# A vision tower's expert stage: norm, bias and second-layer matmuls moved to ACT's table visit, PSUM banks reassigned

## The chip, the cores and the metric

The kernel runs on one core of a Trainium2 chip. The metric is the device time of one execution in microseconds (us), lower is better. TensorE (PE), VectorE (DVE), ScalarE (ACT) and GpSimd (POOL) each run their own list of instructions in order; SyncE (SP) issues DMAs. They meet by semaphores. TensorE writes its results to PSUM, eight banks `ps[:, bank, 0:512]`.

## The reference, cut to what matters

Sixteen images are cut into 784 patches each; a tokenizer gives 64 features per patch, three copies of the tokens are joined (2352 tokens), a pair of state-space scans runs over them, and last comes a layer of eight experts. Only this last part is touched. For every token x of 64 features:

```
n      = (x - mean(x)) / sqrt(var(x) + eps)         # the norm of the expert layer
logits = n @ router.T ;  e = the two largest of softmax(logits), made to sum to 1 -> combine[token, 8]
y      = sum over 8 experts of combine[:, e] * (gelu(n @ w1[e] + b1[e]) @ w2[e] + b2[e])
out    = x + n + y
```

The sum of the token, its norm and the experts is what the kernel stores; the term with b2 is computed as combine @ b2.

## The kernel before, in words

The tokenizer and the scans take the first 1420 us. `experts` (line 1090 on) then works in units of 294 tokens of a pair of images; the two images lie in the two halves of the 128 partitions. There are 8 pairs with 8 units each. Two units make a **couple**; there are 32, four to one turn of a hardware loop (`Fori` over the pairs). One couple has eight **steps**: four pairs of experts for its first unit, four for its second. A step is one `first` on TensorE (two matmuls in two row groups into one of two pairs of banks), one `gelu` of 588 columns on ACT (line 1353), one `scale` on DVE that multiplies by the routing weights (line 1475) and one `second` on TensorE that adds into the output bank `BO` (line 1280). `first` runs three steps ahead of the scale.

Between these steps the lists, written out by hand, prepare later couples. For couple c + 3: `centre` (matmul that takes the mean off, one shared bank `BV`, line 1228), `keep_centred` (DVE's copy to `cen`, line 1394), `square` on ACT (line 1323), `variance` (matmul, again bank `BV`, line 1236), `keep_variance` (ACT copies the first unit's variance so that the bank comes free, line 1329). For couple c + 2: `logits` (line 1246, bank `BT`), `shift`, `choose` and `route` on DVE, which end in `comb`, the routing weights. For couple c + 1: `turn` (three transposes of `comb` into bank `BT`, line 1255) and `spread`, which is DVE's copy to `comb_t` (line 1462), SyncE's store to `comb_d` and SyncE's eight loads `cb`, each broadcasting four rows over the partitions (lines 1156 and 1161). A `second` of a unit's first step is preceded by the bias matmul from `comb_t` (line 1276).

At the end of a couple ACT makes its **visit** to another function table: a table load (line 1378), `exponent` for the routing, two logarithms of the variance (lines 1334, 1336), one `norm` exponential (line 1342), and a table load back ahead of the next gelu. GpSimd then multiplies `cen` by the result to get `xn` and adds `hx` to get `res` (lines 1200, 1205).

SyncE's body for couple c is: `spread(c + 1)`, that is wait for `comb_t`, store, wait for its landing, eight loads; then the two `hx` loads of couple c + 4 into the buffers of couple c (line 1172); then the two stores of the finished units (line 1175). It can't issue the `hx` loads before the eight `cb` loads are issued, and these not before `comb_t` is there.

The functions of the diff, and the lists that call them:

Of the kernel before, what the change touches and what calls it, by code (L numbers as in the profile page):

```python
# [14 lines left out]
D = 64  # L15
# [6 lines left out]
NE = 8  # L22
# [29 lines left out]
    ("router", 128, 2 * NE), ("ew1", 128, 4 * 128), ("eb1", 128, 4), ("ew2", 128, 4 * D), ("eb2", 32, 4 * D),  # L52
# [9 lines left out]
def vit_tower(nc, x, wpack, out):  # L62
    with ExitStack() as top:
# [9 lines left out]
        comb_d = nc.dram_tensor("comb_d", (2, 4 * NE, CK), F32, kind="Internal").ap()  # L73
# [1016 lines left out]
def experts(nc, ps, sem, w, w3, h2_d, comb_d, out, v_eps):  # L1090
# [12 lines left out]
    with ExitStack() as ctx:  # L1103
        def sb(name, shape, dt=F32):
# [4 lines left out]
        comb_t = [sb(f"comb_t{k}", [4 * NE, CK]) for k in range(2)]  # L1109
        cb = [[sb(f"cb{k}_{s}", [128, 2, CK]) for s in range(STEPS)] for k in range(2)]  # L1110
        sq, osb = ([sb(f"{n}{k}", [128, CK]) for k in range(2)] for n in ("sqe", "oute"))
        var0 = sb("var0", [128, CK])
# [3 lines left out]
        comb = sb("comb", [TT, 2 * G * NE])  # L1116
# [4 lines left out]
        per_unit = dict(c_mm=1, sq=1, cen=1, v_mm=1, xn=1, res=1, h_mm=NQE, hid=NQE, scaled=NQE, l2_mm=NQE,  # L1121
                        o_done=1)
        per_couple = dict(var0=1, ln=2, rs=1, lg_mm=1, mx=1, shift=1, e=1, choose=CHOOSE, route=ROUTE,
                          tr_mm=1, comb_t=1)
# [19 lines left out]
        BV, BO, BT, BH = 0, 1, 2, 4  # L1144
# [40 lines left out]
        def _(pool):  # L1185
# [9 lines left out]
            def normalize(m, k, cpl):  # L1195
                pool.wait_ge(S["h_mm"], unit("h_mm", m - NCK, NQE))
                pool.wait_ge(S["res"], unit("res", m - NCK, 1))
                pool.wait_ge(S["cen"], unit("cen", m, 1))
# [23 lines left out]
        def _(pe):  # L1222
            def centre(m, k, loads, cpl):
                pe.wait_ge(hx_in[k // 2], 32 * loads)
                if k % 2 == 0:
                    pe.wait_ge(S["ln"], couple("ln", cpl - 1, 2))
                pe.wait_ge(S["cen"], unit("cen", m, 0))
                nc.tensor.matmul(ps[:, BV, 0:CK], w("cen"), hx[k][:, :], start=True, stop=True).then_inc(S["c_mm"], 1)  # L1228

            def variance(m, k, cpl):  # L1230
                if k % 2 == 0:
                    pe.wait_ge(S["cen"], unit("cen", m, 2))
                else:
                    pe.wait_ge(S["var0"], couple("var0", cpl, 1))
                pe.wait_ge(S["sq"], unit("sq", m, 1))
                nc.tensor.matmul(ps[:, BV, 0:CK], w("avg"), sq[k % 2][:, :], start=True, stop=True)\  # L1236
                    .then_inc(S["v_mm"], 1)

            def logits(m, k, cpl):

                pe.wait_ge(S["xn"], unit("xn", m, 2))
                pe.wait_ge(S["comb_t"], couple("comb_t", cpl - 1, 1))
                for u in range(2):
                    for t in range(NTT):
                        at = NE * (4 * t + 2 * u)
                        mm = nc.tensor.matmul(ps[0:TT, BT, at:at + 2 * NE], xn[k + u][:, TT * t:TT * t + TT],  # L1246
                                              w("router"), start=True, stop=True)
                mm.then_inc(S["lg_mm"], 1)

            def turn(cpl, read):  # L1250

                pe.wait_ge(S["shift"], couple("shift", read, 1))
                pe.wait_ge(S["route"], couple("route", cpl, ROUTE))
                for t in range(NTT):
                    mm = nc.tensor.transpose(ps[0:4 * NE, BT, TT * t:TT * t + TT],  # L1255
                                             comb[:, 4 * NE * t:4 * NE * t + 4 * NE], w("ident"))
                mm.then_inc(S["tr_mm"], 1)

# [11 lines left out]
            def second(n, j, s, c):  # L1270

                q, u = s % NQE, s // NQE
                if q == 0:
                    pe.wait_ge(S["o_done"], unit("o_done", n, u))
                    pe.wait_ge(S["comb_t"], couple("comb_t", c, 1))
                    nc.tensor.matmul(ps[:, BO, 0:CK], w3("eb2", 2)[:, u, :], comb_t[j % 2][:, :],  # L1276
                                     start=True, stop=False)
                pe.wait_ge(S["scaled"], unit("scaled", n, s + 1))
                for im in range(2):
                    mm = nc.tensor.matmul(ps[64 * im:64 * im + 64, BO, 0:CK], w3("ew2", 4)[:, q, :],  # L1280
# [4 lines left out]
            for c in range(3):  # L1285
                if c == 2:
                    turn(0, 0)
                if c > 0:
                    logits(2 * c - 2, 2 * c - 2, c - 1)
                for u in range(2):  # L1290
                    centre(2 * c + u, 2 * c + u, 1, c)
                for u in range(2):
                    variance(2 * c + u, 2 * c + u, c)
# [3 lines left out]
            with pe.Fori(0, PAIRS) as i:  # L1297
                for j in range(COUPLES):
                    c = i * COUPLES + j
                    n = i * NCK + 2 * j  # L1300
                    k6 = 2 * j + 6
                    for s in range(STEPS):
                        if s > 0:
                            first(n, j, s + 2)
                            second(n, j, s - 1, c)
                        if s == 0:
                            turn(c + 1, c + 1)
                        if s == 1:
                            logits(n + 4, (2 * j + 4) % NCK, c + 2)
                        if s in (2, 3):  # L1310
                            u = s - 2
                            centre(n + 6 + u, (k6 + u) % NCK, i + k6 // NCK + 1, c + 3)
                        if s in (4, 5):
                            variance(n + 2 + s, s - 4, c + 3)
                    first(n, j, STEPS + 2)
                    second(n, j, STEPS - 1, c)

        @block.scalar
        def _(act):
            def square(m, k):  # L1320
                act.wait_ge(S["v_mm"], unit("v_mm", m - 1, 0))
                act.wait_ge(S["cen"], unit("cen", m, 1))
                nc.scalar.activation(sq[k % 2][:, :], cen[k % 4][:, :], ACT.Square).then_inc(S["sq"], 1)

            def keep_variance(m, cpl):

                act.wait_ge(S["ln"], couple("ln", cpl, 0))
                act.wait_ge(S["v_mm"], unit("v_mm", m, 1))
                nc.scalar.activation(var0[:, :], ps[:, BV, 0:CK], ACT.Copy).then_inc(S["var0"], 1)

            def log_variance(m, cpl):
                act.wait_ge(S["rs"], couple("rs", cpl, 0))
                act.wait_ge(S["var0"], couple("var0", cpl, 1))
                nc.scalar.activation(lnv[:, 0, :], var0[:, :], ACT.Ln, bias=v_eps).then_inc(S["ln"], 1)  # L1334
                act.wait_ge(S["v_mm"], unit("v_mm", m, 2))
                nc.scalar.activation(lnv[:, 1, :], ps[:, BV, 0:CK], ACT.Ln, bias=v_eps).then_inc(S["ln"], 1)  # L1336

            def norm(m, cpl):

                act.wait_ge(S["xn"], unit("xn", m, 0))  # L1340
                act.wait_ge(S["ln"], couple("ln", cpl, 2))
# [16 lines left out]
            for c in range(3):  # L1358
                square(2 * c, 2 * c)
                square(2 * c + 1, 2 * c + 1)  # L1360
                keep_variance(2 * c, c)
                if c > 0:
                    exponent(c - 1)
                log_variance(2 * c, c)
# [20 lines left out]
        def _(dve):  # L1385
# [5 lines left out]
            def keep_centred(m, k):  # L1391
                dve.wait_ge(S["xn"], unit("xn", m - 4, 1))
                dve.wait_ge(S["c_mm"], unit("c_mm", m, 1))
                nc.vector.tensor_copy(cen[k % 4][:, :], ps[:, BV, 0:CK]).then_inc(S["cen"], 1)

            def shift(cpl):

                lg = ps[0:TT, BT, 0:2 * G * NE].rearrange("p (g e) -> p g e", e=NE)
# [41 lines left out]
            def route(cpl):  # L1440
# [12 lines left out]
                dst = comb[:, :].rearrange("p (a e im) -> p a im e", e=NE, im=2)  # L1453
# [4 lines left out]
            def spread(cpl, b, writes):  # L1458
# [3 lines left out]
                nc.vector.tensor_copy(comb_t[b][:, :], ps[0:4 * NE, BT, 0:CK]).then_inc(S["comb_t"], 1)  # L1462

            def finish(n, k, stores):
# [3 lines left out]
                nc.vector.tensor_tensor(osb[k % 2][:, :], ps[:, BO, 0:CK], res[k][:, :], ALU.add)\  # L1468
# [8 lines left out]

            dve.wait_ge(ready, 1)
            for c in range(3):
                if c == 2:  # L1480
                    route(0)
                    spread(0, 0, 1)
                if c > 0:
                    shift(c - 1)
                    for part in range(5):
                        choose(c - 1, part)
                keep_centred(2 * c, 2 * c)
                keep_centred(2 * c + 1, 2 * c + 1)
            route(1)
# [123 lines left out]
```

## Time and profile before

| | |
|---|---|
| median of 3 runs | 2070.78 us (2068.21 to 2081.85) |
| profiled execution, its span | 2064.89 us, 2063.1 us |
| TensorE busy over the span | 1558.6 us (76%) |
| DVE, ACT, POOL busy | 1438.1, 1369.1, 1015.7 us |
| the experts' loop | from about 1467 us to the end |
| cb loads: size, issue to landing | 294.0 KB, 5.2 us |
| hx loads | 147.0 KB, 4.9 us |

The busy times are of the whole program; in the experts' loop TensorE is busy for nine tenths of the time. A row of a timeline has the start, the duration and in brackets the idle time of the engine ahead of it with what ended it. Rows of matmuls are pipelined, so the distance from one start to the next says more than the duration. A row of busy time by stretch has the stretch, its length, the busy time and number of instructions of PE, weight loads, DVE, ACT and POOL, then the granted TensorE clock as a share of full speed, the DMA share and GB/s. A row of a DMA has the size of one and the median time from issue to landing.

### The profile page before, as it was taken

What the parts mean: (1) busy time and instruction counts of PE and PEld (TensorE: products, weight loads), DVE (VectorE), ACT (ScalarE), POOL (GpSimd) and SP (SyncE); (2) the same over time, 40 slices, a digit from 0 to 9 for tenths busy, and PEclk for the clock granted to TensorE, in tenths of its full rate; (3) what the DMA queues carried; (4) which work ended last, traced back from release to release, by engine and by line L of the source; (5) the groups of instructions that cost most, each with busy time, mean ns of one, the idle gap of its engine ahead of it and who ended that gap; (6) DMA issues with size and microseconds to landing.
All of it is one profiled execution on the core that took longest, in us unless ns stands there. A gap on an engine that the chain in (4) does not pass through costs nothing. (4 is left out here: it accounts for less than half of the span.)

```text
span 2063.1 us, 28840 instructions
## 1 busy us (share of the span) xinstructions
PE 1558.6 (76%) x7185; PEld 585.1 (28%) x7185; DVE 1438.1 (70%) x2196; ACT 1369.1 (66%) x1812; POOL 1015.7 (49%) x696
## 2 busy tenths in 40 slices
PE   6777437777777777776777777774889899889988
PEld 3333112222222222222222222222333333333433
DVE  3343128988898889888988898881466666666566
ACT  3667357776787778777877787771466656666566
POOL 2221138677877787777777877672122112221121
PEclk9999658899999899998999999896799999999999
DMA  4221169999999999999999999992445545445445
GB/s 152 78 78 58 43 152 216 242 241 243 241 245 237 242 240 247 237 247 237 246 236 249 235 246 234 249 239 76 144 150 170 174 164 174 151 164 178 156 149 172
DMA packets 131390, 393.67 MB, mean 191 GB/s; under 512 B 18657, under 2 KB 47873, under 8 KB 131073
## 3 DMA queue, kind: packets, MB, share of 16 engines
q10 hardware_dynamic: 37440, 209.28, 43.6%
q1 hardware_dynamic: 93888, 183.81, 30.0%
q14 instruction: 52, 0.42, 0.1%
q8 instruction: 10, 0.16, 0.0%
HBM read 329.26 MB, written 43.23 MB: 181 GB/s over the span
## 5 line engine op out<-in xcount | busy, mean ns | idle before, releaser
L718 POOL TENSOR_TENSOR cps<-dap,bcs 128x785 f32<-128x785 f32 x256 | 474.7, 1860 | 238.7 <-ACT dap L897 238.7
L1067 DVE TENSOR_TENSOR_SCAN ps<-dap,ps 128x786 f32<-128x786 f32 x256 | 458.9, 1793 | 55.1 <-ACT dap L894 55.0
L814 PE MATMUL ps<-chs,wsb 128*64 128x512 f32 (+1 forms) x1024 | 450.1, 568 | 60.8 <-ACT yall L962 59.3
L820 PE MATMUL ps<-cps,wdel 128*64 128x512 f32 (+1 forms) x1040 | 457.5, 569 | 2.7 <-ACT yall L962 2.7
L894 ACT ACTIVATE dap<-dts,aneg 128x786 f32<-128x786 f32 x257 | 242.8, 945 | 101.7 <-DVE dele L1077 89.7
L751 PE MATMUL ps<-stack,selbc 96*128 96x512 bf16 (+1 forms) x516 | 141.2, 357 | 223.0 <-DVE chs L1082 214.6
L1200 POOL TENSOR_TENSOR xn<-cene,rse 128x294 f32<-128x294 f32 x68 | 50.5, 763 | 509.2 <-ACT rse L1342 509.2
L897 ACT ACTIVATE dap<-dts,aneg 128x786 f32<-128x786 f32 x257 | 241.5, 940 | 58.8 <-POOL cps L718 58.8
L1353 ACT ACTIVATE hid<-ps,wsb 128x588 f32<-128x588 f32 x257 | 188.6, 746 | 136.8 <-PE ps L1266 136.3
L1047 DVE TENSOR_TENSOR ps<-ps,bcs 128x786 f32<-128x786 f32 x257 | 247.6, 963 | 37.9 <-PE ps L751 36.7
L1082 DVE TENSOR_TENSOR chs<-ps,bcs 128x785 f32<-128x785 f32 x256 | 247.7, 968 | 0.0
L1266 PE MATMUL ps<-xn,wsb 64*128 64x294 f32 x1036 | 202.6, 469 | 44.5 <-ACT hid L1353 44.5
L1475 DVE TENSOR_TENSOR hsc<-cb,hid 128x588 f32<-128x588 f32 x257 | 199.1, 775 | 41.9 <-ACT hid L1353 38.7
L814 PEld LDWEIGHTS ps<-chs,wsb 128*64 128x64 f32 x1024 | 129.4, 147 | 327.0 <-issue 234.0
L1280 PE MATMUL ps<-hsc,wsb 128*64 128x294 f32 x1024 | 186.0, 442 | 0.0
L751 PEld LDWEIGHTS ps<-stack,selbc 96*128 96x128 bf16 x516 | 32.9, 98 | 376.9 <-DVE chs L1082 300.4
L820 PEld LDWEIGHTS ps<-cps,wdel 128*64 128x64 f32 x1040 | 131.9, 147 | 7.3 <-issue 6.9
L1266 PEld LDWEIGHTS ps<-xn,wsb 64*128 64x128 f32 x1036 | 80.0, 189 | 136.2 <-ACT hid L1353 89.8
L962 ACT ACTIVATE yall<-ps 32x785 f32<-32x785 f32 x132 | 108.1, 819 | 10.5 <-PE ps L820 7.3
L166 POOL TENSOR_TENSOR xsq<-xin 96x1568 f32<-96x1568 f32 x16 | 45.4, 2857 | 133.1 <-DMA xin<-x_dram 133.1
L791 PE MATMUL ps<-xc,wsb 64*128 64x274 f32 (+1 forms) x272 | 78.5, 660 | 35.6 <-ACT bcs L945 27.1
L807 PE MATMUL ps<-fin,wsb 128*64 128x392 f32 x408 | 98.2, 615 | 9.0 <-issue 9.0
(172 smaller groups left out, 2446.2 us busy)
## 6 DMA issues: line engine op xcount, KB each, us to landing
dts<-dts_d ACTq DMA_DIRECT2D x260, 786.0 KB, 10.6
cb<-comb_d SPq DMA_DIRECT2D x264, 294.0 KB, 5.2
stack<-parts SPq DMA_DIRECT2D x204, 98.2 KB, 10.5
dts_d<-dtsb SPq DMA_DIRECT2D x17, 786.0 KB, 10.9
hx<-h_d SPq DMA_DIRECT2D x72, 147.0 KB, 4.9
h_d<-osb SPq DMA_DIRECT2D x102, 98.0 KB, 14.5
xin<-x_dram SPq DMA_DIRECT2D x16, 588.0 KB, 5.5
out_dram<-oute SPq DMA_DIRECT2D x64, 147.0 KB, 3.0
```

What stands on the lines that cost most here:

```text
L718: tt(cp[t % 8][:, :], dap[k][:, 1, 0:TC], bcs[par][:, d, 1, 0:TC], ALU.mult)\
L814: return nc.tensor.matmul(ps[0:64, BY + a, 0:size], lhs, ch[t % 2][:, at:at + size], start=(t % NJ == 0), stop=(t % NJ == NJ - 1))
L820: return nc.tensor.matmul(ps[64:128, BY + a, 0:size], wdel[t // QJ % 2][:, 64 * j:64 * j + 64], cp[t % 8][:, at:at + size], start=(j == 0) ...
L894: nc.scalar.activation(dap[k][:, 0, :], dts[t % 4][:, 0, :], ACT.Exp, scale=aneg[:, t:t + 1])\
L897: nc.scalar.activation(dap[k][:, 1, :], dts[t % 4][:, 1, :], ACT.Exp, scale=aneg[:, t:t + 1])\
L1047: nc.vector.tensor_tensor(x, x, bcs[par][:, t // NJ, 0, :], ALU.mult).then_inc(T["dbx"], 1)
L1067: nc.vector.tensor_tensor_scan(x, dap[k][:, 0, :], x, 0.0, ALU.mult, ALU.add)\
L1082: nc.vector.tensor_tensor(ch[k][:, :], x[:, 0:TC], bcs[par][:, d, 1, 0:TC], ALU.mult)\
L1266: mm = nc.tensor.matmul(ps[:, BH + 2 * (s % 2) + im, 0:CK], w3("ew1", 4)[rows, q, :], xn[k][rows, :], start=True, stop=True)
L1280: mm = nc.tensor.matmul(ps[64 * im:64 * im + 64, BO, 0:CK], w3("ew2", 4)[:, q, :], scaled[s % 4][:, im, :], start=False, stop=(q == NQE - 1))
L1353: nc.scalar.activation(hid[s % 4][:, :, :], ps[:, b:b + 2, 0:CK], ACT.Gelu, bias=w("eb1")[:, q:q + 1]).then_inc(S["hid"], 1)
L1475: nc.vector.tensor_tensor(scaled[g % 4][:, :, :], cb[b][g % STEPS][:, :, :], hid[g % 4][:, :, :], ALU.mult)\
```

## The change

PSUM: `BV` becomes two banks (0, 1) and `BO` two banks (2, 3), one for each unit of the couple; `BT` goes. The logits go into bank `BV`, the transposes into bank `BV + 1`.

- `centre` works on both units of a couple at once, from `hx` of couple **c + 4**, and stands at the end of the body behind `second(n, 7)`; it was at steps 2 and 3, for couple c + 3.
- `squares` on ACT reads the centred values from PSUM, at step 1. `variance` makes both units at step 5; `keep_variance` goes; `log_variance` is one instruction over both banks and stands first in the visit.
- `bias` is a function of its own: the biases of both units, from rows 0 to 31 and 32 to 63 of `comb_t`, at the end of the body. `comb`, `comb_t` and `comb_d` are padded to 64 rows for it.
- `turn` moves from step 0 to step 2, `logits` from 1 to 3; on DVE `spread` moves from behind scale 0 to behind scale 3, `shift` to step 4, the parts of `choose` spread over steps 4 to 7; `finish` of the second unit, `keep_centred` and `route` come ahead of the next couple's scale 0.
- `first(n, j, STEPS + 2)`, which waits for the first gelu after the visit, becomes the last thing of the body.
- SyncE's list is the same but for the row offset in `comb_d`.

```diff
-        BV, BO, BT, BH = 0, 1, 2, 4
+        BV, BO, BH = 0, 2, 4
...
-                    at = 2 * NE * (s // NQE) + 4 * (s % NQE)
+                    at = 32 * (s // NQE) + 4 * (s % NQE)
...
+            def centre(j, loads, cpl):
+                pe.wait_ge(hx_in[j], 32 * loads)
+                pe.wait_ge(S["ln"], couple("ln", cpl - 1, 1))
+                for u in range(2):
+                    nc.tensor.matmul(ps[:, BV + u, 0:CK], w("cen"), hx[2 * j + u][:, :], start=True, stop=True)\
+                        .then_inc(S["c_mm"], 1)
+
+            def variance(cpl):
+                pe.wait_ge(S["cen"], couple("cen", cpl, 2))
+                pe.wait_ge(S["shift"], couple("shift", cpl - 1, 1))
+                pe.wait_ge(S["comb_t"], couple("comb_t", cpl - 2, 1))
+                for u in range(2):
+                    pe.wait_ge(S["sq"], couple("sq", cpl, u + 1))
+                    mm = nc.tensor.matmul(ps[:, BV + u, 0:CK], w("avg"), sq[u][:, :], start=True, stop=True)
+                mm.then_inc(S["v_mm"], 1)
...
+            def bias(n, b, cpl):
+                pe.wait_ge(S["comb_t"], couple("comb_t", cpl, 1))
+                pe.wait_ge(S["o_done"], unit("o_done", n, 0))
+                for u in range(2):
+                    rows = slice(32 * u, 32 * u + 32)
+                    nc.tensor.matmul(ps[:, BO + u, 0:CK], w("eb2")[rows, :], comb_t[b][rows, :],
+                                     start=True, stop=False)
...
-                    k6 = 2 * j + 6
-                    for s in range(STEPS):
-                        if s > 0:
-                            first(n, j, s + 2)
-                            second(n, j, s - 1, c)
-                        if s == 0:
-                            turn(c + 1, c + 1)
-                        if s == 1:
+                    for s in range(1, STEPS):
+                        first(n, j, s + 2)
+                        second(n, s - 1)
+                        if s == 2:
+                            turn(c + 1)
+                        if s == 3:
                             logits(n + 4, (2 * j + 4) % NCK, c + 2)
-                        if s in (2, 3):
-                            u = s - 2
-                            centre(n + 6 + u, (k6 + u) % NCK, i + k6 // NCK + 1, c + 3)
-                        if s in (4, 5):
-                            variance(n + 2 + s, s - 4, c + 3)
+                        if s == 5:
+                            variance(c + 3)
+                    second(n, STEPS - 1)
+                    centre(j, i + 2, c + 4)
+                    bias(n + 2, (j + 1) % 2, c + 1)
                     first(n, j, STEPS + 2)
-                    second(n, j, STEPS - 1, c)
...
+            def squares(cpl):
+                for u in range(2):
+                    act.wait_ge(S["v_mm"], couple("v_mm", cpl - 1, 1))
+                    act.wait_ge(S["cen"], couple("cen", cpl, u + 1))
+                    nc.scalar.activation(sq[u][:, :], ps[:, BV + u, 0:CK], ACT.Square).then_inc(S["sq"], 1)
+
+            def log_variance(cpl):
                 act.wait_ge(S["rs"], couple("rs", cpl, 0))
-                act.wait_ge(S["var0"], couple("var0", cpl, 1))
-                nc.scalar.activation(lnv[:, 0, :], var0[:, :], ACT.Ln, bias=v_eps).then_inc(S["ln"], 1)
-                act.wait_ge(S["v_mm"], unit("v_mm", m, 2))
-                nc.scalar.activation(lnv[:, 1, :], ps[:, BV, 0:CK], ACT.Ln, bias=v_eps).then_inc(S["ln"], 1)
+                act.wait_ge(S["v_mm"], couple("v_mm", cpl, 1))
+                nc.scalar.activation(lnv[:, :, :], ps[:, BV:BV + 2, 0:CK], ACT.Ln, bias=v_eps).then_inc(S["ln"], 1)
...
-                        if s == 4:
-                            square(n + 6, 2 * j + 6)
-                        if s == 5:
-                            square(n + 7, 2 * j + 7)
-                        if s == 6:
-                            keep_variance(n + 6, c + 3)
+                        if s == 1:
+                            squares(c + 3)
                     nc.scalar.preload_act_table_set("natural_log_exp_and_others")
+                    log_variance(c + 3)
                     exponent(c + 2)
-                    log_variance(n + 6, c + 3)
                     norm(n + 6, c + 3)
...
-                    for g in range(STEPS):
-                        if g > 0:
-                            scale(n, g, j % 2, i * 2 + (j // 2 + 1))
-                        if g == 0:
+                    for g in range(1, STEPS):
+                        scale(n, g, j % 2, i * 2 + (j // 2 + 1))
+                        if g == 3:
                             spread(c + 1, (j + 1) % 2, i * 2 + ((j + 1) // 2 + 1))
-                        if g == 1:
+                        if g == 4:
                             shift(c + 2)
-                        if g in (2, 3):
-                            keep_centred(n + 4 + g, 2 * j + 4 + g)
-                        if g == 4:
+                            choose(c + 2, 0)
+                        if g == 5:
                             finish(n, 2 * j, i * COUPLES + (j + 1))
-                            choose(c + 2, 0)
-                        if g in (5, 6):
-                            choose(c + 2, 2 * g - 9)
-                            choose(c + 2, 2 * g - 8)
+                            choose(c + 2, 1)
+                        if g == 6:
+                            choose(c + 2, 2)
+                            choose(c + 2, 3)
+                        if g == 7:
+                            choose(c + 2, 4)
+                    finish(n + 1, 2 * j + 1, i * COUPLES + (j + 1))
+                    keep_centred(c + 4, j % 2)
                     route(c + 2)
                     scale(n, STEPS, (j + 1) % 2, i * 2 + ((j + 1) // 2 + 1))
-                    finish(n + 1, 2 * j + 1, i * COUPLES + (j + 1))
```

## Rows read from the trace of the kernel before

**Rows 1.** The chain of waits in order of time: start us, us, what; ACT's table load.

```profile
1553.25 1.28 ACT L1378
...
1645.60 1.28 ACT L1378
...
1663.40 1.28 ACT L1378
...
1999.49 1.28 ACT L1378
```

**Rows 2.** Timeline of TensorE in one couple: start, us, line, operation [idle <-releaser].

```profile
1644.02 0.77 PE L1266 MATMUL ps<-xn,wsb 64*128 64x294 f32 x4
...
1650.85 0.77 PE L1266 MATMUL ps<-xn,wsb 64*128 64x294 f32 x4 [1.35 <-ACT hid L1353]
...
1652.19 0.43 PE L1255 MATMUL ps<-wsb,comb 98*32 98x98 f32 x3
...
1652.55 0.77 PE L1266 MATMUL ps<-xn,wsb 64*128 64x294 f32 x4
...
1653.24 0.76 PE L1276 MATMUL ps<-comb_t,wsb 32*128 32x294 f32 x2
...
1654.58 1.21 PE L1246 MATMUL ps<-wsb,xn 128*98 128x16 f32 x12
...
1657.06 0.76 PE L1228 MATMUL ps<-hx,wsb 128*128 128x294 f32 x2
...
1657.75 0.77 PE L1266 MATMUL ps<-xn,wsb 64*128 64x294 f32 x4
```

**Rows 3.** Timeline of DVE in the same couple.

```profile
1648.52 0.25 DVE L1446 TENSOR_TENSOR r_num<-r_both,r_e 98x96 f32<-98x96 f32 x1
...
1649.35 0.38 DVE L1455 TENSOR_TENSOR comb<-r_num,r_rden 98x96 f32<-98x96 f32 x1
...
1652.75 0.45 DVE L1462 COPY comb_t<-ps 32x294 f32<-32x294 f32 x1
...
1657.86 0.47 DVE L1394 COPY cene<-ps 128x294 f32<-128x294 f32 x1 [0.63 <-PE ps L1228]
...
1658.24 0.76 DVE L1475 TENSOR_TENSOR hsc<-cb,hid 128x588 f32<-128x588 f32 x1
```

**Rows 4.** Timeline of SyncE's DMA issues in the same couple.

```profile
1653.39 0.37 SPq L1156 DMA_DIRECT2D comb_d<-comb_t  x1
...
1660.29 1.14 SPq L1172 DMA_DIRECT2D hx<-h_d  x2
```

**Rows 5.** DMA landings, us: that couple's second hx; all hx; output stores.

```profile
hx<-h_d SPq DMA_DIRECT2D x1, 147.0 KB, 5.1
...
DMA to landing us min/median/max: 4.6/4.9/6.4
...
out_dram<-oute SPq DMA_DIRECT2D x64, 147.0 KB, 3.0
```

**Rows 6.** Timeline around one end of the loop, DVE and TensorE.

```profile
1616.85 0.45 DVE L1462 COPY comb_t<-ps 32x294 f32<-32x294 f32 x1 [3.03 <-issue]
1617.45 1.18 PE L1246 MATMUL ps<-wsb,xn 128*98 128x16 f32 x12 [1.75 <-DVE comb_t L1462]
```

**Rows 7.** Busy time by stretch: a regular one, and one loop's end.

```profile
1628.00:1685.00 57.00, 52.94 (x295) 22.52 (x291) 38.83 (x99) 37.63 (x57) 11.22 (x13) 1.00 0.50 168
1618.00:1620.00 2.00, 2.00 (x16) 1.03 (x15) 0.85 (x3) 0.62 (x1) 0.00 (x0) 0.87 0.07 19
1620.00:1622.00 2.00, 2.00 (x6) 0.94 (x6) 0.77 (x2) 0.13 (x1) 0.00 (x0) 0.50 0.82 239
1622.00:1624.00 2.00, 2.00 (x10) 0.56 (x8) 0.81 (x2) 1.20 (x2) 0.00 (x0) 0.78 1.00 335
```

**Rows 8.** Timeline: TensorE's first centring, and its first matmul released by a gelu.

```profile
1426.89 1.32 PE L1228 MATMUL ps<-hx,wsb 128*128 128x294 f32 x2 [7.05 <-DMA hx<-h_d]
...
1466.76 0.77 PE L1266 MATMUL ps<-xn,wsb 64*128 64x294 f32 x4 [1.18 <-ACT hid L1353]
```

More of the change, by code:

```diff
@@ L1108, in experts @@
         cen = [sb(f"cene{k}", [128, CK]) for k in range(4)]
-        comb_t = [sb(f"comb_t{k}", [4 * NE, CK]) for k in range(2)]
+        comb_t = [sb(f"comb_t{k}", [64, CK]) for k in range(2)]
         cb = [[sb(f"cb{k}_{s}", [128, 2, CK]) for s in range(STEPS)] for k in range(2)]
         sq, osb = ([sb(f"{n}{k}", [128, CK]) for k in range(2)] for n in ("sqe", "oute"))
-        var0 = sb("var0", [128, CK])
         lnv, rs = sb("lnve", [128, 2, CK]), sb("rse", [128, 2, CK])
@@ L1120, in experts @@
         CHOOSE, ROUTE = 10, 4
[L1121 to L1124, printed above, removed]
+        per_unit = dict(xn=1, res=1, h_mm=NQE, hid=NQE, scaled=NQE, l2_mm=NQE, o_done=1)
+        per_couple = dict(c_mm=2, cen=2, sq=2, v_mm=1, ln=1, rs=1, lg_mm=1, mx=1, shift=1, e=1, choose=CHOOSE,
+                          route=ROUTE, tr_mm=1, comb_t=1, v_free=1)
         S = {n: sem("e_" + n) for n in {**per_unit, **per_couple}}
@@ L1197, in normalize @@
                 pool.wait_ge(S["res"], unit("res", m - NCK, 1))
-                pool.wait_ge(S["cen"], unit("cen", m, 1))
+                pool.wait_ge(S["cen"], couple("cen", cpl, 2))
                 pool.wait_ge(S["rs"], couple("rs", cpl, 1))
@@ L1222, in _ @@
         def _(pe):
[L1223 to L1237, printed above, removed]
+            def centre(j, loads, cpl):
[12 more added lines that the diff above has]
+                mm.then_inc(S["v_mm"], 1)
             def logits(m, k, cpl):
                 pe.wait_ge(S["xn"], unit("xn", m, 2))
-                pe.wait_ge(S["comb_t"], couple("comb_t", cpl - 1, 1))
+                pe.wait_ge(S["cen"], couple("cen", cpl + 1, 1))
+                pe.wait_ge(S["sq"], couple("sq", cpl + 1, 1))
                 for u in range(2):
@@ L1268, in first, with second @@
                 mm.then_inc(S["h_mm"], 1)
-            def second(n, j, s, c):
+            def second(n, s):
                 q, u = s % NQE, s // NQE
[L1273 to L1277, printed above, removed]
                 pe.wait_ge(S["scaled"], unit("scaled", n, s + 1))
                 for im in range(2):
-                    mm = nc.tensor.matmul(ps[64 * im:64 * im + 64, BO, 0:CK], w3("ew2", 4)[:, q, :],
+                    mm = nc.tensor.matmul(ps[64 * im:64 * im + 64, BO + u, 0:CK], w3("ew2", 4)[:, q, :],
                                           scaled[s % 4][:, im, :], start=False, stop=(q == NQE - 1))
@@ L1284, in _ @@
             pe.wait_ge(ready, 1)
[L1285 to L1293, printed above, removed]
+            centre(0, 1, 0)
+            variance(0)
+            centre(1, 1, 1)
+            logits(0, 0, 0)
+            variance(1)
+            centre(2, 1, 2)
+            turn(0)
+            logits(2, 2, 1)
+            variance(2)
+            centre(3, 1, 3)
+            bias(0, 0, 0)
             first(0, 0, 0)
@@ L1338, in norm @@
             def norm(m, cpl):
                 act.wait_ge(S["xn"], unit("xn", m, 0))
-                act.wait_ge(S["ln"], couple("ln", cpl, 2))
+                act.wait_ge(S["ln"], couple("ln", cpl, 1))
                 nc.scalar.activation(rs[:, :, :], lnv[:, :, :], ACT.Exp, scale=-0.5).then_inc(S["rs"], 1)
@@ L1389, in _, with keep_centred @@
             tt, v = nc.vector.tensor_tensor, nc.vector
[L1391 to L1394, printed above, removed]
+            def keep_centred(cpl, par):
+                dve.wait_ge(S["xn"], unit("xn", cpl * 2 - 4, 2))
+                for u in range(2):
+                    dve.wait_ge(S["c_mm"], couple("c_mm", cpl, u + 1))
+                    v.tensor_copy(cen[2 * par + u][:, :], ps[:, BV + u, 0:CK]).then_inc(S["cen"], 1)
             def shift(cpl):
-                lg = ps[0:TT, BT, 0:2 * G * NE].rearrange("p (g e) -> p g e", e=NE)
+                lg = ps[0:TT, BV, 0:2 * G * NE].rearrange("p (g e) -> p g e", e=NE)
                 dve.wait_ge(S["lg_mm"], couple("lg_mm", cpl, 1))
@@ L1476, in scale @@
                     .then_inc(S["scaled"], 1)
+            nc.vector.memset(comb[:, :, 2 * NE:4 * NE], 0.0)
             dve.wait_ge(ready, 1)
-            for c in range(3):
-                if c == 2:
-                    route(0)
+            keep_centred(0, 0)
+            keep_centred(1, 1)
+            for c in range(2):
+                if c == 1:
                     spread(0, 0, 1)
[L1483 to L1489, printed above, removed]
+                shift(c)
+                for part in range(5):
+                    choose(c, part)
+                keep_centred(c + 2, c % 2)
+                route(c)
             scale(0, 0, 0, 1)
@@ L1581, in pack_weights @@
     put("ew2", f("w2").reshape(4, 2, D, D).transpose(2, 1, 0, 3).reshape(128, 4, D))
-    eb2 = np.zeros((2, NE, 2, 2, 2, D), np.float32)
-    for u in range(2):
-        for im in range(2):
-            eb2[u, :, im, u, im] = f("b2")
+    eb2 = np.zeros((2, 2, NE, 2, 2, D), np.float32)
+    for im in range(2):
+        eb2[:, 0, :, im, im] = f("b2")
     put("eb2", eb2)
```

39 lines of the change are left out of this document (15 added, 24 removed).

## The prediction

> **What bounds the kernel now.** The page comes first: the span is 2063.1 us and the profiled execution took 2064.9, so 1.8 lies around the span; the median of the three runs shown is 2070.8, 5.9 above the profiled one. All sums below are made against the profiled execution and carried over to the median at the end. Only the last 600 us, the experts, are touched.
>
> Second, the chain of waits in order of time gives the rhythm. The first table load of ACT's visit comes once per couple: 17.80 us between neighbours, 446.24 us over 24 couples, so 18.59 on average [rows 1]. The difference, 4 x 0.79 = 3.2 us, falls once in four couples, at the loop's end.
>
> Third, the timeline of one couple (write F for a pair of `first` matmuls, S for `second`, numbered by step). TensorE's starts follow each other without a gap, except for one idle of 1.35 us in which F waits for the first gelu after ACT's visit [rows 2]. So a regular couple is 17.80 - 1.35 = 16.45 us of TensorE work. Its pieces, start to start: F 0.69 (1652.55 to 1653.24), the transposes of `turn` 0.36, S 1.34 - 0.69 = 0.65, a bias 1.34 - 0.65 = 0.69, one centring 0.69 [rows 2]. TensorE is the bound, with a small bubble at the visit.
>
> **The change on TensorE alone.** One thing gets cheaper: the two biases run in two row groups. The two matmuls of an F do so already and take 0.69 together, as much as one centring, so I take 0.69 for both biases, a saving of 0.69; bounds are 0 (no overlap) and 0.69. New work per couple: 15.76. The idle of 1.35 goes: S7, two centrings and the biases now stand ahead of the F that waits for the gelu. On ACT the copy of the variance goes and two logarithms become one; on DVE nothing gets shorter. Both engines idle more than these take, so this is priced at nothing. If nothing new waited, a couple would cost about 16.3.
>
> **The change in what waits.** Here is the term that decides. Before, couple c's body centred couple c+3, whose `hx` was loaded in the preceding turn of SyncE's loop, with time to spare (landed at 1666.1, as worked out below; the centring that needs it comes at 1657.06 + 17.80 = 1674.9). Now the body of c centres c+4 at its end, and that wait (`hx_in[j]` at 32(i+2)) is met only by the loads that SyncE issues in this same body. SyncE issues them behind the eight `cb` loads, and these behind `comb_t` of c+1. The change also moves the transposes that make `comb_t` from s = 0 to s = 2, and DVE's copy behind `scale` 3. So a loop closes: centring, route, transposes, SyncE, `hx`, centring. Call X the start of the first centring.
>
> From X to the transposes: TensorE alone needs two centrings 1.38, biases 0.69, F2, F3, S0, F4, S1 = 3 x 0.69 + 2 x 0.65 = 3.37, together 5.44. DVE is slower. Its first copy starts 0.80 after a centring's start (1657.06 to 1657.86), the second at 0.69 + 0.80 = 1.49 [rows 2, 3]; the next operation starts 0.38 after a copy's start, so `route` begins near X + 1.9, its last operation 0.83 later, and `scale` 0 near X + 3.1, done by 3.9 [rows 3]. S0 then starts near X + 4.0 in place of 3.45; F4, S1: the transposes start at X + 6.0.
>
> From the transposes to `comb_t`: 1652.19 to 1652.75 + 0.45 = 1653.20, so 1.0 [rows 2, 3]. DVE has finished `scale` 3 by then (X + 6.0), so it does not add.
>
> From `comb_t` to `hx`: the store of `comb_d` at 1653.39, the eight `cb` loads, the `hx` issues from 1660.29; two issues last 1.14 together, so the second starts 0.57 to 0.8 after the first, near 1661.0, and it landed 5.1 later, at 1666.1 [rows 4, 5]. That is 12.9 after `comb_t`. Bounds: `hx` landings go from 4.6 to 6.4 [rows 5], so 12.4 to 14.2. `comb_d` has twice the rows now, two tenths of a us at most.
>
> The turn of the loop is 6.0 + 1.0 + 12.9 = **19.9 us**. What TensorE can do between the transposes and the centring is 15.76 - 5.44 = 10.3 us, against 13.9 to wait: a new idle of 3.6. ACT's visit is covered by it: from its first table load to the F that it releases is 5.25 us [rows 1, 2]; F7 starts 4.3 after the transposes, gelu 7 ends some 1.6 after that (1644.02 to 1645.60), so the release is at 11.2, before 13.9.
>
> The loop's end stays. DVE idles 3.03 us there with no releaser [rows 6]. The gap now comes behind `scale` 0 and ahead of `scale` 1, which S1 needs ahead of the transposes, so it lies on the loop: scale 1 would have waited 0.3 for nothing, I take 2.7, or 0.7 per couple. Average 20.6 against 18.59: +2.0, times 32 couples = **+64**.
>
> The prologue: three serial rounds at the lower clock, from 1426.89 to 1466.76 [rows 8]. With two banks the second variance no longer waits for a copy and centring of the next couple is hidden. No row shows the new order; bounds 0 and -10 (a quarter of 39.9), I take **-4**.
>
> The clock: in regular couples the granted clock is 1.00, that is 2.4 GHz, with one idle of 1.35. Around the loop's end a second idle of 1.75 follows that one [rows 6], and then the clock falls: 0.87, 0.50, 0.78 over three stretches of 2 us [rows 7], 1.2 GHz in the middle. That loses 2 x (0.13 + 0.50 + 0.22) = 1.7 us of full-speed work. Six of the seven loop ends I looked at show such a fall. The new idle of 3.6 in every couple is longer than these two together (3.1). If the fall comes behind X it delays the transposes by 1.7 less the 0.56 that TensorE has to spare behind DVE (6.0 - 5.44): 1.2 per couple. If it comes after the transposes it is hidden in the idle: 0. So the bounds are 0 and 1.7 per couple; I take 1.2 because the falls seen begin within some 2.5 us of the idle's end: 32 x 1.2 = **+38**.
>
> Sum: 64 - 4 + 38 = +98, so 2163 profiled and 2169 as a median.
>
> A rule that speaks the other way: the Trainium skill, DMA: Bandwidth & Descriptors, Anatomy of one DMA, puts a transfer at some 2.0 us plus its bytes over 436 GB/s, which makes an estimate of 2.3 us for one `hx` load. The trace disagrees at this place (5.1, behind eight `cb` loads). By the page the turn would be 2.8 us shorter, 17.1, and the time near 2044.
>
> **Rivals.**
>
> A. The forecast above: 0.52, 2150 to 2190.
>
> B. The same loop, the clock not falling or only where it is hidden: +60, 2131, within 2115 to 2145. For: a single idle never brought a fall here, in any regular couple. Against: the new one is almost three times as long. 0.31.
>
> C. `hx` lands sooner, since stores of the same size do so in 3.0 [rows 5]. Then 2.1 us less: 17.8 + 0.7 = 18.5 a couple, no difference, and with -4 the median is near 2064. Against: nothing in the change takes the `cb` loads from ahead of it. 0.06.
>
> D. Faster: centring never waits. It decides at 10.3 us from the transposes to landed `hx` in place of 13.9; a chain of about 12 breaks even. A couple is then 16.3 + 0.7 = 17.0, -1.6 x 32 = -51 and -4: 2016. It asks that SyncE's issues or the landings be 3.6 us shorter, and the shortest landing seen gives 0.5. The same holds if I misread which load the wait is for. 0.05.
>
> E. Worse: the bigger `comb_d`, biases that don't overlap, more collision of the two `hx` loads with the store of `oute`: a turn of 21.5 with the clock low. 2195 to 2240. 0.06.
>
> **How the numbers follow.** The likeliest case is A: 2169. Against 8 in 10, the range must leave out C, D and part of E: 2112 to 2192 holds B, A but for a little, and nothing of C. Within 1% is what a measurement of this kernel can't tell from no change (20.7 us). Faster is D and a trace of C: 0.05; the same is most of C and a little of B's lower end: 0.05; slower 0.90.
>
> **What would show it.** In the timeline of a regular couple: TensorE idle some 3.6 us ahead of the first centring, released by the `hx` DMA; the visit's table loads 20 to 21 us apart, 2.7 to 3 more once in four; ACT idle behind its visit; F no longer waiting for the gelu; a half clock behind each idle. Wrong would be: centring without a wait (D), a wait under 2 us (C), clock 1.00 throughout (B), or two biases at 1.38. What would sink it all is a `cb` train that drains much faster with its start placed elsewhere.

## The result, and the profile after

The changed kernel takes 2212.1 us, the median of four runs (2204.9 to 2215.1), against 2074.4 for the kernel before (four runs, 2068.2 to 2081.9). The ratio is 1.066, with a 95% interval of 1.063 to 1.070: 138 us slower. The profiled execution has a span of 2207.6 us against 2063.1, so 144.5 more. The forecast was slower by 98 us, 2169, with a range up to 2192. The direction and the wait that the forecast named held; the price of the lower clock did not, and the time lies above the range.

The page of the changed kernel: the span, the busy time by engine, TensorE's granted clock in 40 slices (tenths of full speed), the chain that ended last by engine, and its largest lines.

```profile
span 2207.6 us, 28655 instructions
...
PE 1624.9 (74%) x7193; PEld 635.4 (29%) x7193; DVE 1431.4 (65%) x2199; ACT 1350.1 (61%) x1742; POOL 998.4 (45%) x696
...
PEclk9889668988988899989998889768778788787787
...
PE 14%; DMA 10%; SPq 8%; issue 2%; DVE 1%; ACT 0%; DVEq 0%; ACTq 0%
DMA hx<-h_d 7%; SPq L1159 7%; PE ps L1275 5%; PE ps L1225 4%; DMA comb_d<-comb_t 3%; PE ps L1284 3%; PE ps L1265 2%; SPq L1170 1%; DVE comb_t L1453 1%; PE ps L1256 1%; PE ps L1234 0%; PE ps L1245 0%; ACT lnve L1332 0%; SPq L1169 0%; DVE hsc L1466 0%
```

Two things are new. The chain passes through DMAs and SyncE's issues, 18% of the span, where before both were at 0%. And the clock in the last third stands at 7 and 8 tenths. TensorE's busy time is 66 us longer, though it has fewer biases to run one after another: the same work at a lower clock.

One turn of the chain of waits of the changed kernel (start us, us, what):

```profile
1699.65 0.47 DVE comb_t L1453
1700.13 2.04 DMA comb_d<-comb_t
1702.19 0.53 SPq L1159
...
1706.65 0.76 SPq L1159
1707.67 0.45 SPq L1170
1708.36 5.18 DMA hx<-h_d
1713.54 0.12 issue
1713.66 2.32 PE ps L1225 x4
1715.98 1.28 PE ps L1265 x4
1717.26 2.26 PE ps L1275 x8
1719.52 1.18 PE ps L1284 x4
1720.70 1.28 PE ps L1275 x4
1721.98 1.13 PE ps L1284 x4
1723.11 0.39 PE ps L1256 x3
1723.59 0.47 DVE comb_t L1453
```

In the names of the prediction, F is a pair of `first` matmuls and S a `second`. This is the loop that it drew: `comb_t`, the store of `comb_d`, eight `cb` issues, the `hx` load, the centring (line 1225), biases (1265), F2, F3, S0, F4, S1, the transposes (1256), `comb_t`. One turn here is 1723.59 - 1699.65 = 23.94 us. It has two legs: from the end of `comb_t` (1700.12) to the centring (1713.66) 13.5 us, and from there to the end of the next `comb_t` (1724.06) 10.4. It is one of the longer turns: they go from 22.1 to 24.5 us, 23.3 on average.

The centring in the timeline of TensorE, and the waits of TensorE for `hx` between 1480 and 2180 us (us in total, times, longest):

```profile
1713.66 2.32 PE L1225 MATMUL ps<-hx,wsb 128*128 128x294 f32 x4 [4.61 <-DMA hx<-h_d]
```

```profile
PE ps L1225 <- DMA hx<-h_d: 136.0, 31, 5.2
```

31 waits with 4.4 us each; 3.6 was forecast. Before, TensorE idled 1.35 us for a gelu once per couple [rows 2], and the centring waited for no DMA. F2 follows the biases here with no idle for a gelu: the bubble that the change was to fill is filled, and a larger one stands next to it.

Busy time by stretch of the changed kernel around this turn, columns as in [rows 7]:

```profile
1708.00:1712.00 4.00, 1.05 (x8) 0.32 (x6) 0.47 (x1) 2.38 (x3) 2.76 (x4) 1.00 1.00 377
1712.00:1714.00 2.00, 0.34 (x1) 0.35 (x2) 0.00 (x0) 0.00 (x0) 0.00 (x0) 0.67 0.69 242
1714.00:1718.00 4.00, 4.00 (x12) 1.99 (x13) 2.35 (x7) 0.83 (x2) 0.00 (x0) 0.50 0.00 0
1718.00:1722.00 4.00, 4.00 (x18) 1.42 (x16) 2.40 (x4) 1.50 (x2) 0.00 (x0) 0.50 0.00 0
1722.00:1724.00 2.00, 2.00 (x11) 0.73 (x11) 0.41 (x2) 0.75 (x1) 0.00 (x0) 0.77 0.00 0
1724.00:1731.00 7.00, 7.00 (x46) 3.49 (x44) 5.14 (x16) 4.42 (x7) 0.00 (x0) 1.00 0.52 161
```

The granted clock falls from 1.00 (2.4 GHz) before the idle is over and stands at 0.50 (1.2 GHz) for all but the last us of the centring leg, with TensorE busy throughout. By the shares of these rows the half clock lasts 10.2 us in all (1.3 + 4 + 4 + 0.9), some 9.3 of them with TensorE at work. At the loop's end before, such a fall was over in some 3.4 us [rows 7]. In stretches of 1 us over the whole loop, 24 of the first 31 falls of the changed kernel last 10.2 us and seven 6.8; together that is 294 us at 1.2 GHz, against 24 in the kernel before.

### The profile page after: what moved, and what is told of

It reads as the page before. It is cut to its first block and busy times, and to the rows that moved or that the text cites. A ratio compares the mean times of both kernels' runs of the same rounds, so it can differ in the third digit from the quotient of the medians.

```text
span 2207.6 us, 28655 instructions
## 1 busy us (share of the span) xinstructions
PE 1624.9 (74%) x7193; PEld 635.4 (29%) x7193; DVE 1431.4 (65%) x2199; ACT 1350.1 (61%) x1742; POOL 998.4 (45%) x696
## 5 line engine op out<-in xcount | busy, mean ns | idle before, releaser
L1047 DVE TENSOR_TENSOR ps<-ps,bcs 128x786 f32<-128x786 f32 x257 | 247.3, 962 | 41.1 <-PE ps L751 39.9
L1275 PE MATMUL ps<-xn,wsb 64*128 64x294 f32 x1036 | 238.0, 557 | 0.0
L1466 DVE TENSOR_TENSOR hsc<-cb,hid 128x588 f32<-128x588 f32 x257 | 193.7, 766 | 39.6 <-ACT hid L1349 29.1
L1284 PE MATMUL ps<-hsc,wsb 128*64 128x294 f32 x1024 | 197.6, 479 | 0.5 <-DVE hsc L1466 0.5
L1225 PE MATMUL ps<-hx,wsb 128*128 128x294 f32 x144 | 83.3, 734 | 150.6 <-DMA hx<-h_d 147.6
L1385 DVE COPY cene<-ps 128x294 f32<-128x294 f32 x72 | 33.5, 465 | 198.8 <-PE ps L1225 198.8
L1327 ACT ACTIVATE sqe<-ps 128x294 f32<-128x294 f32 x70 | 29.1, 417 | 175.5 <-DVE cene L1385 175.5
L1275 PEld LDWEIGHTS ps<-xn,wsb 64*128 64x128 f32 x1036 | 102.1, 231 | 109.4 <-issue 72.9
```

The lines of the kernel that those rows point to most:

```text
L1047: nc.vector.tensor_tensor(x, x, bcs[par][:, t // NJ, 0, :], ALU.mult).then_inc(T["dbx"], 1)
L1275: mm = nc.tensor.matmul(ps[:, BH + 2 * (s % 2) + im, 0:CK], w3("ew1", 4)[rows, q, :], xn[k][rows, :], start=True, stop=True)
L1284: mm = nc.tensor.matmul(ps[64 * im:64 * im + 64, BO + u, 0:CK], w3("ew2", 4)[:, q, :], scaled[s % 4][:, im, :], start=False, stop=(q == NQ ...
L1466: nc.vector.tensor_tensor(scaled[g % 4][:, :, :], cb[b][g % STEPS][:, :, :], hid[g % 4][:, :, :], ALU.mult)\
```

## The experiments

Each kernel is one edit away from a kernel named. Times are medians, those of a single run are called so. The kernel before, run beside them, gave 2072.8 (loads first in either kernel, half way, five fillers), 2075.7 (DVE's loop, the rows of `comb_d`) and 2076.3 (two fillers, a single run).

### The hx loads issued first

```diff
                 for j in range(COUPLES):
-                    spread(p * COUPLES + (j + 1), ...)
                     for c in (2 * j, 2 * j + 1):
                         sp.wait_ge(S["res"], unit("res", p * NCK + c, 1))
                         sp.dma_start(hx[c][:, :], ...)
+                    spread(p * COUPLES + (j + 1), ...)
```

> The changed kernel with one edit: in SyncE's body the two hx loads are issued ahead of spread(c + 1) instead of behind its eight cb loads. Theory 1 (the wait for hx is the whole slowdown, the half clock follows from its idle): TensorE's idle of 4.6 us ahead of the centring goes, the clock stays near 1.00, TensorE is the bound with some 15.8 us of work a couple and 16.3 to 17.0 us from couple to couple in place of 23.3: 2208 - 32 x 6.5 = about 2000, between 1990 and 2025, faster than the kernel before. Rival (the moved spread, the longer comb_d or DVE's new order costs time of its own): the idle goes to another wait, and it ends between 2060 and 2150.

Measured: 2014.6 us (2008.6 to 2019.7), ratio to the kernel before 0.974 (0.971 to 0.977). Theory 1 stands: the two `hx` loads issued earlier are worth 197 us, and the change turns from 6.6% slower into 2.6% faster. The centrings in the chain of waits of this kernel:

```profile
1489.56 1.20 PE ps L1225 x4
...
1504.99 1.20 PE ps L1225 x4
...
1520.39 1.20 PE ps L1225 x4
...
1543.17 1.20 PE ps L1225 x4
...
1558.57 1.20 PE ps L1225 x4
```

A regular couple takes 15.4 us, against 17.8 before [rows 1] and 23.9 in the changed kernel. But one in four takes longer, 22.8 here and 22.5 on average over the seven loop ends. So the regular couple is better than the 16.3 that the prediction priced for this case, and the loop's end costs 7.1 us on average in place of 3.2. Ahead of the `cb` loads the `hx` loads also land sooner, in 3.1 us (median) in place of 5.0.

### Half way

```diff
                 for s in range(STEPS):
+                    if s == 4 and between:
+                        between()        # the two hx loads
                     at = 32 * (s // NQE) + 4 * (s % NQE)
```

> The changed kernel with the hx loads issued behind the fourth cb load instead of the eighth. Theory 1: the loop centring, comb_t, SyncE, hx shortens by four issues of 0.6 us = 2.4 us, and the landing by some tenths; the idle ahead of the centring falls from 4.6 to about 2; if the half clock depends on the length of that idle it mostly goes too, so 20.9 us a couple with it (2130) or about 18.5 without it (2055). Rival (hx's place in the queue doesn't matter): 2208 as before.

Measured in a single run: 2029.3 us. Less than either number; the rival, no change, is out. In the timeline of TensorE the idle ahead of the centring is down to 0.91 to 1.26 us:

```profile
1708.87 1.25 PE L1228 MATMUL ps<-hx,wsb 128*128 128x294 f32 x4 [0.91 <-DMA hx<-h_d]
...
1725.63 1.25 PE L1228 MATMUL ps<-hx,wsb 128*128 128x294 f32 x4 [1.26 <-DMA hx<-h_d]
```

A couple takes 16.4 to 16.8 here. So four issues (2.4 us) taken off the loop, and a landing in 4.2 us in place of 5.0 (medians), shorten it by 7: the idle shortens, and with it goes the half clock. In this kernel the clock falls at six of the seven loop ends, and apart from them only twice, at 1496 and 1551, behind idles of 2.09 and 1.89 us ahead of the centring. An idle costs more than its own length.

### Fillers in the idle

```diff
-                pe.wait_ge(hx_in[j], 32 * loads)
                 pe.wait_ge(S["ln"], couple("ln", cpl - 1, 1))
+                for _ in range(0 if isinstance(loads, int) else 5):
+                    nc.tensor.matmul(ps[:, BV, 0:CK], w("avg"), w("ew1")[:, 0:CK], start=True, stop=True)
+                pe.wait_ge(hx_in[j], 32 * loads)
```

> The changed kernel with five extra matmuls of 128x294 (3.5 us at the full clock, results overwritten) on TensorE between its wait for the logarithm and its wait for hx, in the loop's centrings only: work that adds nothing to the result and fills the idle. Theory 1b (2 us or more of the 23.3 are the lower clock behind the idle): the granted clock goes to about 1.00, from centring to comb_t 10.4 us becomes about 7.5, 20.5 to 21 us a couple, 2120 to 2135 in all. Rival (the clock's fall is hidden in the wait and costs nothing): 2200 to 2215; or the fillers delay the centring: more.

Measured: 2132.0 us (2118.3 to 2140.3), ratio to the kernel before 1.030 (1.024 to 1.036). Work added to TensorE, which then had less idle and a higher clock, made the kernel 80 us faster. One turn with fillers, centring (line 1227) and `comb_t`, and the clock over it:

```profile
1666.93 1.26 PE L1227 MATMUL ps<-hx,wsb 128*128 128x294 f32 x4 [1.73 <-DMA hx<-h_d]
...
1673.03 0.46 DVE L1455 COPY comb_t<-ps 64x294 f32<-64x294 f32 x1 [0.58 <-PE ps L1258]
...
1686.78 1.26 PE L1227 MATMUL ps<-hx,wsb 128*128 128x294 f32 x4 [1.68 <-DMA hx<-h_d]
```

```profile
1668.00:1674.00 6.00, 5.61 (x36) 2.41 (x35) 5.29 (x12) 3.33 (x6) 0.00 (x0) 1.00 0.00 1
```

The clock is 1.00, the centring leg is 1673.49 - 1666.93 = 6.6 us in place of 10.4, the SyncE leg 13.3, the turn 19.85. From the first to the last `hx` wait of the chain, 31 turns apart, it is 2115.27 - 1475.66 = 639.6 us, and in the changed kernel 2196.97 - 1475.77 = 721.2. The difference is 82 us. It is the price of the lower clock at the least, since eleven falls of 3.4 to 10.2 us are left in this kernel, at its seven loop ends and in four regular turns.

### Two fillers

The same edit with 2 in place of 5.

> The changed kernel with two extra matmuls (1.2 to 1.4 us at the full clock, results overwritten) in place of five ahead of the wait for hx: an idle of about 3.2 us is left of 4.6, which is near the 3.6 that the prediction worked with. Theory 1b in its strong form (any idle of 3 us or more in a couple brings the half clock for 8 us): the fall stays in every couple, about 23 us a couple, 2195 to 2215. The prediction's form (such an idle costs 1.7 us of full-speed work, in a fall of 3.4 us): about 21.5 us a couple, 2140 to 2160. Third: no fall at this length, then as with five, 2120 to 2135.

Measured in a single run: 2178.6 us, between the changed kernel and the one with five fillers, and in none of the three ranges expected. TensorE still idles about 3 us:

```profile
1700.79 2.33 PE L1227 MATMUL ps<-hx,wsb 128*128 128x294 f32 x4 [2.75 <-DMA hx<-h_d]
...
1724.40 2.33 PE L1227 MATMUL ps<-hx,wsb 128*128 128x294 f32 x4 [3.02 <-DMA hx<-h_d]
...
1746.97 1.66 PE L1227 MATMUL ps<-hx,wsb 128*128 128x294 f32 x4 [2.96 <-DMA hx<-h_d]
```

The first two centrings run at half speed (2.33 us for four records; at full speed it is 1.26), the third in part. So an idle of 3 us still brings a fall in nearly every couple, but a shorter one: in stretches of 1 us, five of the first 30 falls of this kernel last 10.2 us, twenty 6.8 and five 3.4. That is 205 us at 1.2 GHz in place of 294, or some 44 us less of full-speed work lost, part of which can hide in the idle; the profiled execution is 31 us faster. Why the falls are shorter stays open. The strong form of theory 1b (any idle of 3 us brings 8 us of half clock) is out, and so is the prediction's form (3.4 us).

### The control on the kernel before

The edit of the first experiment in the kernel before.

> The kernel before with SyncE's hx loads ahead of spread, the same edit as in the changed kernel. There the hx load had 9 us to spare, so theory 1 expects no change: 2065 within 5. If the cb train gains or loses by the new order it shows here: more than 10 us either way.

Measured in a single run: 2073.8 us, beside 2072.8 for the kernel before on the same chip (2064.3 to 2075.1). No change. It lies outside the 2065 within 5 that was expected, because 2065 was the time of one execution, at the low end of what that kernel takes. The early loads are worth nothing by themselves: they repair a wait that only the change made.

### DVE's loop unrolled, then written out

Both on the kernel with the early loads. First four loop ends in place of eight, then none.

```diff
-            with dve.Fori(0, PAIRS) as i:
-                for j in range(COUPLES):
+            with dve.Fori(0, PAIRS // 2) as h:
+                for r in range(2):
+                    i = h * 2 + r
+                    for j in range(COUPLES):
```

> The kernel with the early hx loads, and DVE's list alone written out for two pairs of images per turn of its loop, so four loop ends in place of eight; every instruction is the same. Theory 2 (DVE's gap at its loop end, 3.24 us with no releaser, costs 7.4 us of a couple there, since TensorE idles 2.6 us and then runs at the lower clock for 10 us): four of eight ends go, 4 x 7.1 = 28 us less, 2014.6 to about 1986. Rival (the cost lies at the loop ends of TensorE or ACT, which stay): no change, 2010 to 2019.

> The same with DVE's list written out in full, without a loop: no loop end on DVE. Theory 2: seven times 7.1 = 50 us less than the kernel with the early hx loads, about 1965, with 15.4 to 15.6 us from couple to couple throughout. Rival 1 (the gap is the other engines'): 2010 to 2019. Rival 2 (a long straight list has gaps of its own, such as fetching instructions): DVE idles without a releaser elsewhere, 1970 to 2010.

Measured: 1983.1 us (1972.2 to 1990.7) and 1966.1 us (1959.1 to 1968.4), against 2014.6 for the kernel they come from, which ran on another chip; ratios to the kernel before 0.954 (0.950 to 0.957) and 0.948 (0.946 to 0.950). Both near what theory 2 had, 1986 and 1965. The first loop end in the kernel with early loads, DVE and TensorE:

```profile
1527.10 2.13 DVE L1466 TENSOR_TENSOR hsc<-cb,hid 128x588 f32<-128x588 f32 x3 [3.24 <-ACT hid L1349]
...
1527.92 1.25 PE L1284 MATMUL ps<-hsc,wsb 128*64 128x294 f32 x4 [2.60 <-DVE hsc L1466]
```

DVE's row names ACT's gelu as releaser, but the gelu of this scale was the second of two that started at 1520.34 and lasted 1.39 together, so done at 1521.73; the 3.24 us are DVE's own, as the 3.03 of [rows 6] were. Behind them the clock, and the whole loop of the kernel written out:

```profile
1528.00:1538.00 10.00, 10.00 (x39) 4.74 (x39) 5.10 (x13) 1.50 (x2) 0.00 (x0) 0.50 0.43 118
```

```profile
1480.00:1940.00 460.00, 447.32 (x2707) 213.28 (x2707) 336.80 (x865) 317.93 (x448) 90.23 (x120) 1.00 0.62 201
```

The first row is the early-load kernel with a half clock for 10 us; the second is the written-out one, in which TensorE is busy for 97% of 460 us at 1.00. A gap of some 3 us costs 7.1 on average because the clock goes with it, and the seven loop ends of the early-load kernel show that within one trace. The one with a fall of 3.4 us makes a couple of 19.7 us; the four with falls of 10.2 make 22.3 to 22.8, the two with 13.7 make 23.9 and 24.1. Half the length of the fall taken off, each costs 1.6 to 2.6 us over the regular 15.4.

### DVE written out in the kernel before

> The kernel before with DVE's list written out in full. Before, a loop end made a couple 3.2 us longer than its neighbours; theory 2 expects seven of these to go, 22 us less: 2043 by one look. Rival (as above): 2065.

Measured in a single run: 2048.4, 27 us below the kernel before beside it (2075.7), where 22 were expected. So the loop end costs there too, but less. Against this kernel the change with early loads, also written out, is 82 us faster (1966.1): that is what the rearrangement is worth with the `hx` wait and DVE's loop end out of its way.

### Only the used rows of comb_d

```diff
-                sp.dma_start(comb_d[b], comb_t[b][:, :]).then_inc(cb_out[b], 16)
+                for half in range(2):
+                    sp.dma_start(comb_d[b, 32 * half:32 * half + 16, :], comb_t[b][32 * half:32 * half + 16, :])...
```

> The changed kernel (late hx loads), with the 32 rows of comb_t that hold weights stored by two DMAs and the 32 rows of zeros left out. Theory 3 (the store of 64 rows makes the way from comb_t to the landed hx 0.5 us longer: 2.06 us from its issue to the first cb issue against 1.58 in the kernel before): 0.3 to 0.5 us a couple less, 10 to 16 us, 2196 to 2202. Rival (the landing time doesn't depend on the rows, or two issues cost as much): 2205 to 2215.

Measured: 2206.0 us (2200.6 to 2212.0), ratio 1.063 (1.060 to 1.066) against 1.066 (1.063 to 1.070): the intervals overlap, so it is not told apart from nothing. 2196 to 2202 was expected; 2206.0 is the rival's. SyncE's issues show why it is small:

```profile
1723.04 0.79 SPq L1155 DMA_DIRECT2D comb_d<-comb_t  x2
1724.97 5.17 SPq L1161 DMA_DIRECT2D cb<-comb_d  x8
```

1.93 us from the first store to the first `cb` issue, against 2.06 with one store of 64 rows (1700.13 to 1702.19). Each of the two stores lands in 1.5 us in place of 2.0 (medians), but the second issue takes back most of it.

## Why the prediction was wrong in size

**The mechanism** (the wait for an `hx` load that SyncE issues behind the `cb` loads): right. TensorE idles ahead of each first centring, released by the `hx` DMA; moving the loads alone takes 197 us away. The idle is 4.4 on average where 3.6 was forecast. Rivals C and D, by which it would wait little or not at all, fell. That the kernel with early loads takes 2014.6, near D's 2016, is chance: its regular couples take 15.4 in place of 16.3 and its loop ends 7.1 in place of 2.7. Rival B, no lower clock, gave 2131, and the kernel whose clock the fillers hold up takes 2132.0. The measured time is in the range of rival E, though of E's reasons the bigger `comb_d` gives only some 0.3 us more than was allowed and the two biases do overlap (0.69 us together); what E shares with the result is a low clock.

**The turn of 19.9 us without the clock**: right in sum, by parts that cancel, which is luck. The way from the centring to the end of `comb_t` was put at 7.0 and is 6.6 with the clock held up: two centrings follow each other in 1.19, where I had taken twice 0.69. From `comb_t` to the centring 12.9 was expected, 13.3 to 13.5 came out. Here the store was under-priced: 64 rows of `comb_d` take 2.06 us to the first `cb` issue (1700.13 to 1702.19). In the kernel before, the store of 32 rows was issued at 1653.39 [rows 4], and the first `cb` load 1.58 later, by SyncE's issues in its timeline:

```profile
1654.97 5.07 SPq L1161 DMA_DIRECT2D cb<-comb_d  x8
```

That is 0.5 us where I allowed two tenths at most. The turn with fillers was 19.85.

**The `hx` landing**: 5.0 and 5.2 us in the turn shown, against 5.1 [rows 5]. The estimate of 2.3 us for one load, worked out from the fit in the Trainium skill (DMA: Bandwidth & Descriptors, Anatomy of one DMA), which that section gives for DMAs on GpSimd's path, doesn't hold behind eight `cb` loads in this trace either, and the measurement decides. Where no `cb` loads stand ahead, the runs come nearer to it: the first `hx` load in the chain of waits of the changed kernel takes 2.34 us, and the median is 2.3 with early loads in the kernel before and 3.1 with early loads in the changed one. (From 17.1 a turn the prediction's own terms give 2042, not 2044.) What that page of the Trainium skill says in Queues, rings and completion order, that each DMA engine takes the descriptors of a ring in order, fits what moving the loads showed: 5.0 us behind the `cb` loads, 3.1 ahead of them.

**The prologue**, -4: the first F that a gelu releases has its weights loaded at 1462.58, against 1466.76 before [rows 8], so -4.2. But the first centring starts at 1431.05 in this execution, against 1426.89, 4.2 later, after stages that the change doesn't touch. The prologue itself is 8.3 us shorter (31.5 against 39.9), so that -4 came out is luck.

**The loop's end**, +0.7 a couple: with the fillers, turns and loop ends together are right to 4 us over 31 turns (639.6 against 31 x 19.9 + 7 x 2.7 = 635.8). In part that is luck too: turns without a fall are often shorter (19.4 to 19.9), and the falls that are left make others longer. In the changed kernel it can't be seen apart.

**The clock**: this is the step that failed. I took 1.2 us a couple, +38, from the falls at the loop ends of the kernel before: 1.7 us of full-speed work lost each, in some 3.4 us of half clock, less a slack. Measured are at least 82 us over 31 turns, 2.6 a couple, and 3.8 in the turn shown (10.4 against 6.6). Two assumptions were wrong. The fall was to begin some time behind the idle; it begins within it, at 1712 to 1714, and so covers the whole leg on the loop. And it lasts 10.2 us in most turns, not 3.4. Even the upper bound that I gave, 1.7 a couple, came from the same 3.4 us and so was no bound. The trace of the kernel before had a row against both assumptions. Of its six falls at loop ends five last 3.4 us, but the one at 1913 lasts 6.8, and it begins ahead of the matmul of 1913.46 that ends the idle:

```profile
1912.00:1914.00 2.00, 0.54 (x4) 0.57 (x4) 1.13 (x2) 0.00 (x0) 0.00 (x0) 0.75 0.01 4
1914.00:1916.00 2.00, 2.00 (x12) 1.96 (x13) 0.26 (x1) 0.00 (x0) 0.00 (x0) 0.50 0.07 19
1916.00:1918.00 2.00, 2.00 (x9) 0.34 (x7) 1.03 (x2) 0.75 (x1) 0.00 (x0) 0.50 0.84 248
1918.00:1920.00 2.00, 2.00 (x8) 1.00 (x6) 0.62 (x2) 0.12 (x1) 0.00 (x0) 0.54 0.81 272
```

The profiled execution lies 46.5 us above its forecast (144.5 against 98). The kernel with five fillers divides this: its span is 2124.1, 61.0 above the kernel before, where the terms without the clock gave 60; the other 83.5 us are what the fillers give back, where the clock was put at 38.

## What to carry to other kernels

When a consumer is moved earlier or reaches one item further ahead, write down which issue of which queue makes its operand and what stands ahead of that issue; here two DMA issues behind eight others cost 197 us, and in the kernel before their move changed nothing. An idle of some microseconds on TensorE has two prices, its length and the half clock behind it, and the second one must be bounded by rows with an idle as long as the new one. Where there are none, take the longest fall in the trace rather than the usual one, and let it cover all that follows on the path. After a repair, look at the loop ends again: a gap that costs 3.2 us a time in one kernel can cost 7.1 in another, because the clock falls for longer.

## What was not expected of the hardware

- After an idle of 4.6 us the granted clock stayed at 0.50 for about 9 us of uninterrupted work, and after loop-end idles of 0.45 and 2.6 us for 10; after the two short idles in the kernel before mostly for about 3.4 [rows 7]. How long a fall lasts did not follow from the length of the idle alone: with some 3 us of idle in each couple it was 3.4, 6.8 or 10.2 us.
- Five more matmuls per couple in the idle made the kernel 80 us faster.
- Two biases with 32 rows each in two row groups took 0.69 us from their start to the next matmul's, as much as one alone:

```profile
1713.98 0.76 PE L1265 MATMUL ps<-comb_t,wsb 32*128 32x294 f32 x4
1714.67 1.26 PE L1275 MATMUL ps<-xn,wsb 64*128 64x294 f32 x8
```

(timeline of TensorE, the kernel with early loads). Two pairs of matmuls of one kind in a row were also denser than two alone: two centrings in 1.19, against 2 x 0.69.
